# A graph network on one core: the last layer's gathered rows get a ring of 14 blocks in place of 7

## The edit

The gathered rows of the last layer no longer use the ring of seven blocks that the four layers share. They get a ring of 14 blocks of their own, laid over the memory of `parts` (the node features cut in three bf16 parts, used in the first layer). GpSimd may now issue block n when `add_features` of block n - 14 is done. Seven semaphores are added; the first seven places use the old ones, whose counts go on from what the earlier layers left. Nothing else in the order or the number of instructions is changed.

```diff
+LAST_LAPS = 14
...
 def slot(l, n):
 
+    if l == 3:
+        place = n % LAST_LAPS
+        earlier = len(range(place, BLOCKS_BEFORE[3], LAPS)) if place < LAPS else 0
+        return place, earlier + n // LAST_LAPS
     g = BLOCKS_BEFORE[l] + n
     return g % LAPS, g // LAPS
...
+        last_gath = over("last_gath", [P, LAST_LAPS * BT, D], F32, parts_at)
+        assert 4 * LAST_LAPS * BT * D <= 2 * NTILE * 3 * D
...
+        last_gathered = gathered + [sem(f"last_gathered{s}") for s in range(LAPS, LAST_LAPS)]
...
                     if l == 3:
-                        after(pool, pre_ready, n - LAPS + 1)
+                        after(pool, pre_ready, n - LAST_LAPS + 1)
...
                         pool.indirect_dma_start(
-                            out=(gath if l > 0 else gath_parts)[:, BT * place + j, :], out_offset=None, in_=table[l],
+                            out=(last_gath if l == 3 else gath if l > 0 else gath_parts)[:, BT * place + j, :], out_offset=None, in_=table[l],
                             in_offset=bass.IndirectOffsetOnAxis(ap=src_sb[:, t:t + 1].bitcast(U32), axis=0),
-                        ).then_inc(gathered[place], 16)
+                        ).then_inc((last_gathered if l == 3 else gathered)[place], 16)
...
                 def add_features(n):
                     dve.wait_ge(edge_mm, n + 1)
                     place, fills = slot(3, n)
-                    dve.wait_ge(gathered[place], 16 * BT * (fills + 1))
+                    dve.wait_ge(last_gathered[place], 16 * BT * (fills + 1))
                     after(dve, block_summed, BLOCKS_BEFORE[3] + n - NMSG + 1)
                     nc.vector.tensor_tensor(msg[:, n % NMSG].rearrange("p t d -> p (t d)"), edge_bank(n)[:, 0:BT * D],
-                                            gath[:, BT * place:BT * (place + 1), :].rearrange("p t d -> p (t d)"), ALU.add).then_inc(pre_ready, 1)
+                                            last_gath[:, BT * place:BT * (place + 1), :].rearrange("p t d -> p (t d)"), ALU.add).then_inc(pre_ready, 1)
```

## The program it belongs to

```python
# h = relu(layernorm(x)); three times, with other weights:
msg_sum = segment_sum(h[src], dst);  agg = msg_sum / max(deg, 1)
out = agg @ W_l.T + b_l + h @ W_r.T          # relu and residual between layers
# last layer
h = relu(layernorm(x))
msg_in = concatenate([h[src], edge_features], axis=1)
messages = silu(msg_in @ mw1 + mb1)
aggregated = segment_sum(messages, dst)
upd_in = concatenate([h, aggregated], axis=1)
x = x + h + silu(upd_in @ uw1 + ub1) @ uw2 + ub2
```

## Where the time went without the edit

| | |
|---|---|
| median of 3 runs | 2914.16 us (2906.91 to 2917.92) |
| the profiled execution | 2910.4 us, its span 2908.6 us |
| first gather of the last layer | at 1634.7 us |
| last gather of the last layer | at 2885.27 us |
| TensorE, VectorE, ScalarE, GpSimd busy over the span | 70%, 36%, 38%, 58% |
| HBM traffic | 152 GB/s over the span |

### Profiler output for the unedited kernel

The page is one execution under the profiler, slowest core; times in us unless marked ns, Lnnn a source line. Parts: engine busy times, 40 slices in busy tenths (PEclk is TensorE's granted clock), DMA queues, the critical chain, the costliest instruction groups (busy, mean ns, idle before and its releaser), DMA issues.

```text
span 2908.6 us, 38353 instructions
## 1 busy us (share of the span) xinstructions
PE 2038.6 (70%) x10734; PEld 1529.2 (53%) x10734; DVE 1043.7 (36%) x3131; ACT 1109.1 (38%) x2015; POOL 1692.3 (58%) x1737
## 2 busy tenths in 40 slices
PE   1588888888688898788888465655565665565656
PEld 1134344434366777466666355555555654555655
DVE  8756666666322222523443211122121212111222
ACT  4665555556465565555666121111111111111111
POOL 4556666663656663656553356666666666666664
PEclk9699999999888889889999665555555555555555
DMA  4477777776566766467765333333333333333332
GB/s 117 157 238 243 240 241 245 238 229 232 173 199 205 216 201 202 132 197 216 213 207 183 99 80 86 88 95 86 90 90 91 89 90 91 86 90 95 87 90 54
DMA packets 262381, 443.63 MB, mean 153 GB/s; under 512 B 34708, under 2 KB 211031, under 8 KB 255511
## 3 DMA queue, kind: packets, MB, share of 16 engines
q1 hardware_dynamic: 196744, 259.07, 29.4%
q0 software_dynamic: 58224, 119.35, 15.0%
q10 hardware_dynamic: 7200, 62.72, 5.5%
HBM read 360.58 MB, written 80.42 MB: 152 GB/s over the span
## 4 chain that ended last, share of the span: by engine, by line
PE 47%; another core or an unknown queue 28%; DVE 10%; issue 7%; ACT 4%; DVEq 2%; ACTq 1%; POOL 1%; DMA 0%; POOLq 0%
PE bank L1050 14%; PE bank L1000 10%; PE bank L1058 7%; PE bank L1080 5%; PE bank L1019 4%; ACT shared L855 2%; PE bank L1022 2%; DVEq L1460 1%; DVE region L1509 1%; DVE onehot L1454 1%; DVE acc L1464 1%; ACT unit L514 1%; PE bank L1166 1%; DVE msg L1548 1%
## 5 line engine op out<-in xcount | busy, mean ns | idle before, releaser
L769 POOL DMA_INDIRECT gath<-table,src_sb x1644 | 1591.4, 968 | 1036.3 <-issue 505.6
L1000 PE MATMUL bank<-onehot,msg 128*128 128x31 f32 x1662 | 354.2, 366 | 491.9 <-DVE acc L1464 458.2
L1050 PE MATMUL bank<-unit,halves 128*128 128x500 f32 x1960 | 578.3, 439 | 102.6 <-ACT unit L514 49.7
L1000 PEld LDWEIGHTS bank<-onehot,msg 128*128 128x128 f32 x1662 | 359.5, 311 | 521.5 <-issue 516.1
L1464 DVE TENSOR_TENSOR acc<-acc,bank 128x31 f32 (+1 forms) x548 | 105.8, 193 | 1353.1 <-remote 933.4
L514 ACT CAST unit<-region 128x500 fp32r<-128x500 f16 x840 | 457.4, 606 | 242.1 <-PE bank L1050 196.0
L938 ACT ACTIVATE msg<-msg 128x384 f32<-128x384 f32 x277 | 144.5, 522 | 1044.0 <-DVE msg L1548 756.0
L1050 PEld LDWEIGHTS bank<-unit,halves 128*128 128x128 f32 x1960 | 383.6, 209 | 221.3 <-ACT unit L514 74.0
L855 ACT CAST shared<-bank 128x490 f32 x600 | 373.3, 622 | 258.7 <-PE bank L1022 177.4
L1080 PE MATMUL bank<-mw,region 128*128 128x128 f32 x1662 | 412.3, 415 | 1.1 <-DVE shared L1595 1.1
L1080 PEld LDWEIGHTS bank<-mw,region 128*128 128x128 f32 x1662 | 357.6, 309 | 12.7 <-issue 12.7
(11 more groups left out here) (148 smaller groups left out, 1281.1 us busy)
## 6 DMA issues: line engine op xcount, KB each, us to landing
region<-counts SPq DMA_DIRECT2D x196, 875.0 KB
counts<-shared ACTq DMA_DIRECT2D x50, 1225.0 KB
region<-in_edge_T SPq DMA_DIRECT2D x138, 384.0 KB
gath<-table,src_sb POOLq DMA_INDIRECT x1644
table<-shared SPq DMA_DIRECT2D x36, 256.0 KB, 2.3
table<-parts SPq DMA_DIRECT2D x12, 384.0 KB, 2.6
acc<-in_x SPq DMA_DIRECT2D x12, 256.0 KB, 5.4
shared<-in_x SPq DMA_DIRECT2D x12, 256.0 KB
```

What stands on the lines that cost most here:

```text
L769: pool.indirect_dma_start(out=(gath if l > 0 else gath_parts)[:, BT * place + j, :], out_offset=None, in_=table[l], in_offset=bass.Indirec ...
L1000: mm = nc.tensor.matmul(summed_in(l, n)[:, 0:W], of, onehot[:, n % HOTS, j, :], start=(j == 0), stop=(j == BT - 1))
L1050: mm = nc.tensor.matmul(sum_bank(ordinal), halves[:, hi, a, :], units[h][:, :], start=(hi == 0 and a == 0), stop=(hi == NTILE - 1 and a == 1))
```

## Timing with the edit

About level: a run takes 0.4% more time than it did.

Over 28 runs of each kernel, the median is 2921.70 us (2908.87 to 2934.28) with the ring of 14 blocks and 2908.24 us (2897.53 to 2922.93) with the ring of seven. The ratio is 1.004, with a 95% interval of 1.0025 to 1.0055: 13.5 us slower by the medians, where 2790 us was forecast.

The account below looks back on a forecast made before the run. The prediction took GpSimd's gathers, 3.74 us a block plus stops, to bound the last layer. 2914 - 127 + 15 = 2802 us, with some weight on 2693 us without stops, gave 2790 us, between 2695 and 2890 us.

Parts of the forecast that it names:

- issuing as the floor: Last layer: GpSimd is busiest, three gathers make 3.74 us of a block's 4.56 us; the rest is waiting for VectorE.
- the 127 us: Last layer: 7/13 of some 236 us of GpSimd's stops, expected to go with a ring of 14.
- some 15 us: End of the last layer: up to seven more blocks left to drain at 2.6 us, added back to the time.
- VectorE not seeing the oldest gathers as landed while GpSimd issues back to back: Last layer's cycle of about 27.1 us: the claimed reason for VectorE's 12.51 us idle and 655.8 us of remote waits.
- If the stop still comes, it comes once in 13 blocks: Last layer: GpSimd stops once in 13 blocks, not once in six; 53.6 us for them, 4.12 us a block.
- The other side: VectorE's waits aren't for gathers, or grow with longer issuing: 2914 to about 2935 us; within 0.5% 0.15, slower 0.07.
- the reading in which the ring matters: Last layer: gathers are seen late, so 14 places spare stops: 2802 us, or near 2693 us without stops; faster 0.78.
- The drain that it named: End of the last layer: a longer drain, part of the case of staying at 2914 us or rising to about 2935 us.
- longer stalls: Last layer: GpSimd runs ahead and stops later, with longer stalls, part of the rise to about 2935 us.

## Review

### Why the prediction was wrong

**What bounds the last layer: not the ring.** The forecast took issuing as the floor, 3.74 us a block, and the rest up to 4.5 us as stops that a longer ring would spare. The stops stayed: those of over 2.6 us add up to 224.4 us with 14 places and to 226.7 us with seven, so the 127 us that the forecast took off for them were 2.3 us. Issuing one gather after another takes 1.25 us each, but with its stops the layer passes one in 1.51 us. With 4, 7, 14 and 28 blocks ahead, 664, 661, 663 and 665 gathers went out in the same 1000 us. With 0.49 us of writing by GpSimd after every block it was 664, with half the waiting for VectorE (93.4 us for 190.5 us), and when one of three gathers was left out a block took 3.17 us and not 4.53 us. The 208.2 us in which GpSimd still waits for a free place are the difference between the two paces and not a want of places. The transfers aren't the limit: the rows of 60 gathers issued in a row, in 75 us, had all been moved 2.7 us after the last.

**The main cause of the 0.4%** is the end of the layer. The gathers took 1251.5 us before and 1250.5 us after, and what follows the last one took 22.4 us before and 41.0 us after, since 12 blocks were left to do and not five. With 28 places 58.5 us were left and the kernel took 1.0102 of the time before (1.0068 to 1.0135). With GpSimd at most four blocks ahead 14.7 us were left, and the ratio was 0.9985 (0.9969 to 1.0001). The forecast had this term, some 15 us for 18.6 us measured (seven blocks at its own 2.6 us are 18 us), but set it against a gain that doesn't exist.

**The step that failed** was the reading of VectorE's long waits: "VectorE not seeing the oldest gathers as landed while GpSimd issues back to back". The wait of over 12 us stands before the add of a block's sum and not before the add of gathered rows, and in VectorE's order that add waits for TensorE alone. ScalarE stood still too, up to 37.50 us, before copies that read no gathered row. What comes late are TensorE's signals, the semaphore counts that tell the other engines of a finished matmul. In the kernel before, GpSimd stopped at 2175.30 us, and at 2178.55, 2178.63, 2178.70 and 2178.78 us the trace has four of them, of two sums and two edge products. That is two blocks' work of 2.6 us each within 0.23 us, and TensorE had been idle for 10.45 us when it went on:

```profile
2166.93 1.63 PE L1080 MATMUL bank<-mw,region 128*128 128x128 f32 x6
2179.01 1.46 PE L1000 MATMUL bank<-onehot,msg 128*128 128x31 f32 x6 [10.45 <-DVE acc L1464]
```

So the work had been done and only the signals were held. In that kernel all 43 waits of over 10 us before an add of a sum ended while GpSimd stood still, 2.7 to 5.3 us after its last gather. The kernel with the rows loaded by plain transfers from SyncE, at over twice the HBM rate, had no wait for a sum of over 3.8 us and took 2220.3 us; with hardly any gathers it took 2089.5 us.

The Trainium skill says in "Perfetto Trace Analysis", under "Summary: the profiler window per engine type", that TensorE's end in a profile is an estimate and that the time in which a semaphore travels is hidden. The trace of the kernel after agrees: a sum's row ends at 2199.35 us, the add that needs it starts at 2214.03 us, and no row shows the signal on its way.

**"If the stop still comes, it comes once in 13 blocks"** failed as well. With 14 places GpSimd stopped 46 times, as against 47, and not some 22. A stop gives VectorE five or six blocks before the signals are held again, however many have landed. Between two stops GpSimd issued 17 gathers on average with 4, 7 and 14 blocks ahead and 16.5 with 28, while at block 100 the blocks issued but not yet added were 6 with seven places, 13 with 14 and 28 with 28.

**The other side** was named rightly, "a longer ring only lets GpSimd run ahead and stop later", for 2914 to 2935 us, and it had a chance of 0.22. What spoke for it stood in the profile read for the forecast: the 655.8 us of remote waits were those of the add of sums, and the forecast's own text said that the profile doesn't show what ends them. It still put the greatest weight on the reading in which the ring matters. The drain that it named is what came; longer stalls came in the first fill alone, and the stops after it were as long as before.

**What stays open.** The runs don't tell what sets the mean pace of 1.5 us, since the rows themselves are moved as fast as they are issued, nor why TensorE's signals, of all things, are held when GpSimd goes faster. Nor do they part GpSimd's issuing from the kind of transfer that it issues, since plain transfers by GpSimd weren't tried. One gather took 1.51 us with three a block and 1.59 us with two, so 1.5 us is no exact constant. That 0.9 us of writing after each block makes the kernel faster, 2894.9 us against 2912.6 us, rests on one run of each; the other writes, the two gathers a block, the plain transfers and the kernel with hardly any gathers are single runs too.

### What to carry to other kernels

Before a ring is made longer, look whether its filling engine waits because places are few or because the whole loop is slower than it. Where the places are few a longer ring may help, which no run here shows; where the loop is slower it fills once, the producer waits as long as before, and only the work left behind the last transfer grows, here 18.6 us for seven blocks. Read a "remote" wait by the instruction that it stands before and by what that instruction waits for in the code, and not by what else is in flight. A producer that is ahead by the ring's whole length at every stop, in steady state, is no sign of a ring that is too short.

### What the runs showed of the hardware

- While GpSimd issues indirect gathers of 128 rows of 512 bytes one after another (0.94 us and 0.30 us between two), TensorE's completion signals come late for VectorE and ScalarE: by up to 43 us in the first fill of the ring of 14 (from the end of the sum's row, 1654.71 us, to the add at 1698.07 us), and by 14.7 us in the later cycle shown. In the kernel before the long waits ended 2.7 to 5.3 us after GpSimd stopped. In the long first fill some came while it still issued.
- With the stops of the loop such gathers passed at a mean of 1.51 us each (1.59 us with two a block). In a row their rows were moved at 1.25 us each, for 60 of them. Plain transfers of the same 64 KB from SyncE passed at 0.67 us each (400 us / 594) and landed in 2.6 us, with no late signal.
- GpSimd's writes of 0.9 us after every three gathers cost nothing, in one run: the gathers in 1000 us were 665 and not 661, and the long waits of the other engines were gone.
- TensorE's granted clock in the last layer went from 0.54 (mostly 1.2 GHz) with gathers to 1.00 (2.4 GHz) without, where TensorE had no idle time: 2.6 and 1.3 us a block while TensorE works. Without the gathers the kernel thus gained from the clock as well, 2089.5 us where 2380 us was expected for the waits alone.
